# Token lists of the experts: placed and scattered chunk by chunk in the first stage, and a last head with 17 whole units

**Profile.** One profiled execution on the slowest core, in us unless ns is written; L12 is line 12 of the kernel. 1 busy time (PEld: TensorE's weight loads), 2 busy tenths in 40 slices (PEclk: granted clock), 3 DMA queues, 4 the chain that ended last, 5 costly groups with the idle time before them and its releaser, 6 DMA issues. The chain is left out here.

```text
span 1974.4 us, 38992 instructions
## 1 busy us (share of the span) xinstructions
PE 1898.4 (96%) x8656; PEld 1426.6 (72%) x8657; DVE 1506.4 (76%) x3466; ACT 1396.2 (71%) x2728; POOL 1351.1 (68%) x1183
## 2 busy tenths in 40 slices
PE   6999999999999999999999999999998889999997
PEld 5787877676767777777777776777756667887876
DVE  5464566888989989899898898998967875666664
ACT  4233323898999989999999899998973235555554
POOL 4111113888988989889889898898947726666664
PEclk9999999999999999999999999999999999999998
DMA  8577758242342422423324233242226766656654
GB/s 265 195 256 259 272 180 283 74 115 63 73 103 61 98 78 63 113 62 86 90 62 114 62 76 101 62 105 70 65 68 192 234 217 102 107 101 105 105 100 66
DMA packets 119241, 242.13 MB, mean 123 GB/s; under 512 B 17632, under 2 KB 54368, under 8 KB 112896
## 3 DMA queue, kind: packets, MB, share of 16 engines
q1 hardware_dynamic: 101120, 205.84, 35.9%
q0 software_dynamic: 18080, 35.81, 10.5%
HBM read 139.28 MB, written 104.21 MB: 123 GB/s over the span
## 5 line engine op out<-in xcount | busy, mean ns | idle before, releaser
L1173 POOL TENSOR_TENSOR probs_lo<-probs,probs_hi 128x512 fp32r<-128x512 f32 x781 | 984.4, 1290 | 160.0 <-ACT probs L1208 158.3
L1207 ACT ACTIVATE probs_hi<-s_ps 128x512 fp32r<-128x512 f32 x905 | 601.6, 665 | 85.8 <-DVE s_ps L1280 81.6
L1208 ACT ACTIVATE probs<-s_ps 128x512 f32<-128x512 f32 x964 | 613.0, 669 | 9.8 <-DVE s_ps L1280 6.4
L1259 DVE TENSOR_REDUCE m_part<-m_ps 128x1 f32<-128x512 f32 x744 | 491.2, 685 | 9.2 <-PE m_ps L1500 5.6
L1516 PE MATMUL s_ps<-q_st,k_st 100*128 100x512 f32 (+3 forms) x880 | 328.1, 413 | 15.5 <-ACT probs L1208 11.7
L1500 PE MATMUL m_ps<-k_st,q_st 98*128 98x512 f32 (+2 forms) x840 | 282.0, 377 | 0.5 <-DVE m_part L1256 0.5
L1535 PE MATMUL o_ps<-probs_hi,v_split 128*96 128x512 f32 (+3 forms) x720 | 268.1, 382 | 1.7 <-POOL probs_lo L1173 1.7
L1256 DVE CUSTOM_DVE_ANT_0 m_ps<-m_ps,mask_row 128x128 f32<-128x128 f32 x496 | 242.0, 498 | 24.0 <-PE m_ps L1500 17.7
L1536 PE MATMUL o_ps<-probs_lo,v_split 128*96 128x512 f32 (+3 forms) x720 | 259.9, 364 | 0.0
L1516 PEld LDWEIGHTS s_ps<-q_st,k_st 100*128 100x128 f32 x880 | 161.8, 190 | 101.4 <-ACT probs L1208 37.7
L621 POOL TENSOR_TENSOR v_rows<-v_raw,v_rows 128x512 fp32r<-128x512 f32 x32 | 41.2, 1291 | 229.2 <-ACT v_rows L677 229.2
(11 more groups left out here) (236 smaller groups left out, 3638.8 us busy)
## 6 DMA issues: line engine op xcount, KB each, us to landing
v_d<-v_rows SPq DMA_DIRECT2D x7, 3072.0 KB, 9.4
v_split<-v_d SPq DMA_DIRECT2D x22, 768.0 KB, 8.4
k_st<-k_hi_d SPq DMA_DIRECT2D x44, 256.0 KB
q_st<-q_hi_d SPq DMA_DIRECT2D x44, 256.0 KB
xn_d<-xs SPq DMA_DIRECT2D x8, 1024.0 KB, 11.8
q_hi_d<-qk_hi SPq DMA_DIRECT2D x32, 256.0 KB, 7.9
q_lo_d<-qk_lo SPq DMA_DIRECT2D x32, 256.0 KB, 7.8
k_hi_d<-qk_hi SPq DMA_DIRECT2D x32, 256.0 KB, 3.4
```

Of the source, the lines that this page charges most:

```text
L1173: nc.gpsimd.tensor_tensor(*low_operands(u), ALU.subtract).then_inc(lo_ready_pool, 1)
L1207: nc.scalar.activation(probs_hi[:, P_SLOT[u]], scores, ACT.Exp, scale=SCALE)
L1208: nc.scalar.activation(scores if kind == "Q" else probs[:, P_SLOT[u]], scores, ACT.Exp, scale=SCALE).then_inc(p_ready, 1)
L1259: V.tensor_reduce(top, scores, AX.X, ALU.max).then_inc(m_taken, 1)
```

**Old kernel.**

| what | value |
|---|---|
| time, median of 3 | 1976.3 us (1975.07 to 1978.12) |
| profiled execution | 1976.38 us |
| its span in the trace | 1974.4 us |
| PE busy | 1898.4 us (96%), 8656 matmul records |
| DVE / ACT / POOL busy | 1506.4 (76%) / 1396.2 (71%) / 1351.1 us (68%) |
| granted clock of PE, mean | 0.991 |

**Reference program.**

```python
def attention(x, Wq, bq, Wk, bk, Wv, bv, Wo, bo):      # x [2, 2048, 512], 16 heads of 32
    q, k, v = heads of x @ W + b
    scores = q @ k.T / sqrt(32) + alibi[head, key]     # causal mask
    ctx = softmax(scores) @ v
    return ctx @ Wo + bo

def experts(h, router_w, norm_w, gate_w, up_w, down_w): # 4096 tokens, 8 experts, top 2, F = 256
    xf = h * rsqrt(mean(h * h) + 1e-6)
    probs = softmax((norm_w * xf) @ router_w.T)
    topw, topi = top_k(probs, 2)
    topw = topw / sum(topw)
    cw = zeros([T, E]).at[arange(T)[:, None], topi].add(topw)
    a = silu(h @ gate_w[e]) * (h @ up_w[e])            # for every expert e
    return sum over e of (a @ down_w[e]) * cw[:, e] * 4

def reference(x, ...):                                 # float32 throughout
    xn = layernorm(x)
    return x + attention(xn, ...) + experts(xn, ...)
```

**Patch.** The one-hot rows, counts and positions of a chunk's tokens are now made in the first stage, right after its routing. VectorE makes them, with two float32 matmuls of 40 columns on TensorE for each chunk. GpSimd scatters the chunk's eight groups of 128 pairs there and then. Each expert has a region of 4096 entries of the list in DRAM, so a position needs no total of the later chunks; the regions are filled with blanks at the start by six transfers where one was. The totals known after the last chunk give the region's row of each of the 71 tiles. At the start of `attend` GpSimd fetches those rows of 128 pairs with one indirect DMA, and in the last head TensorE turns them into columns and a short chain on VectorE and ScalarE makes the shares from the difference of the two logits. The router's matmuls of a chunk move from behind its q and k tiles to between them. The last head now has 17 whole units (the even ones) and 17 split ones.

```diff
-LAST_WHOLE = [u for u in range(NS) if u not in (21, 23, 25, 27, 29, 30)]
+LAST_WHOLE = [u for u in range(NS) if u % 2 == 0]
...
-STEPS_PER_PAIR = 34
+LIST_ROWS = E * TT + P
+STEPS_PER_PAIR = 50
...
+        list_d = dram("list_d", [LIST_ROWS * P, 2], I32)
         v_d = dram("v_d", [B, H, P, QT * VS], F32)
...
+        def no_tokens():
+            for row in range(0, LIST_ROWS, NMT):
+                n = min(NMT, LIST_ROWS - row)
+                yield t["list_d"][row * P:(row + n) * P, :].rearrange("(p n) o -> p (n o)", p=P), t["no_pairs"][:, 0:2 * n]
...
-                             (t["list_d"].rearrange("(p n) o -> p (n o)", p=P), t["no_pairs"]),
+                             (pairs[:, :, :, :].rearrange("p a k c -> p (a k c)"), t["token_pairs"]),
+                             *no_tokens(),
...
+            def list_tokens(c, par):
+                pool.wait_ge(pos_ready, c + 1)
+                pool.sem_inc(held, 1)
+                for j in range(TPC):
+                    for n in range(TOP_K):
+                        at = TOP_K * j + n
+                        nc.gpsimd.indirect_dma_start(
+                            out=t["list_d"], out_offset=bass.IndirectOffsetOnAxis(ap=pos[par][:, at:at + 1], axis=0),
+                            in_=chunk_pairs[par][:, j, n, :], in_offset=None).then_inc(listed, 16)
+                pool.wait_ge(listed, 16 * TPC * TOP_K * (c + 1))
+                pool.sem_inc(pairs_used, 1)
             pool.sem_inc(v_low_ready, TPC)
             with nc.gpsimd.Fori(0, NCH // 2 - 1) as i:
                 for par in range(2):
                     for j in range(TPC):
                         v_low(2 * i + par, par, j)
+                    list_tokens(2 * i + par, par)
             for j in range(TPC):
                 v_low(NCH - 2, 0, j)
+            list_tokens(NCH - 2, 0)
             pool.wait_ge(pj_ready, NJ * (NCH - 1) + 1)
             for p in range(2):
                 pool.wait_ge(xn_stored[p], 16 * NCH // 2)
             for r in range(1, HEADS_RING):
                 ones(r)
+            list_tokens(NCH - 1, 1)
             for j in range(TPC):
                 v_low(NCH - 1, 1, j)
...
+                step(nc.vector.tensor_copy(first_p[:, :], pairs[:, 0, 0, 0:1]))
+                step(nc.vector.tensor_scalar(first_p[:, :], first_p[:, :], float(P), None, ALU.mult))
+            def choose(c, par):
+                step(nc.vector.tensor_copy(idx_f[:, :, :], best_at[:, :, 0:TOP_K]))
+                step(nc.vector.tensor_tensor(hot[:, :, :, :].rearrange("p j k e -> p (j k) e"),
+                                             idx_f[:, :, :].rearrange("p j k -> p (j k)").unsqueeze(2).to_broadcast([P, TPC * TOP_K, E]),
+                                             numbers.unsqueeze(1).to_broadcast([P, TPC * TOP_K, E]), ALU.is_equal))
+                step(nc.vector.tensor_tensor(both[:, 0:TPC], hot[:, :, 0], hot[:, :, 1], ALU.add))
+                for j in range(TPC):
+                    last = nc.vector.tensor_tensor(ahead_of[:, j + 1], ahead_of[:, j], both[:, j], ALU.add)
+                    if j < TPC - 1:
+                        step(last)
+                last.then_inc(hot_ready, 1)
+                dve.wait_ge(pairs_used, c + 1)
+                nc.vector.tensor_copy(chunk_pairs[par][:, :, :, 0], pairs[:, bass.ds(TPC * c, TPC), :, 0])
+                for n in range(TOP_K):
+                    nc.vector.tensor_tensor(chunk_pairs[par][:, :, n, 1].bitcast(F32), best[:, :, 1 - n], best[:, :, n], ALU.subtract)
+            def positions(c, par, last=False):
+                dve.wait_ge(hot_ready, c + 1)
+                dve.wait_ge(counted, c + 1)
+                if last:
+                    nc.vector.tensor_scalar(padded_i[:, :], pr[:, HOT:HOT + E], float(P - 1), None, ALU.add)
+                step(nc.vector.tensor_tensor(base[:, :, :], pr[:, 0:HOT].rearrange("p (j e) -> p j e", j=TPC),
+                                             regions[:, :].unsqueeze(1).to_broadcast([P, TPC, E]), ALU.add))
+                nc.vector.tensor_copy(ahead_of[:, 0], ahead_of[:, TPC]).then_inc(ranked, 1)
+                for n in range(TOP_K):
+                    ins = nc.vector.tensor_tensor(hot[:, :, n], hot[:, :, n], base[:, :, :], ALU.mult)
+                step(ins)
+                step(nc.vector.tensor_reduce(pos_f[:, :], hot[:, :, :, :].rearrange("p j k e -> p (j k) e"), AX.X, ALU.add))
+                nc.vector.tensor_copy(pos[par][:, :], pos_f[:, :]).then_inc(pos_ready, 1)
...
+            def tiles_of_experts():
+                shift = P.bit_length() - 1
+                step(nc.vector.tensor_scalar(padded_i[:, :], padded_i[:, :], shift, shift, ALU.logical_shift_right,
+                                             ALU.logical_shift_left))
+                step(nc.vector.tensor_copy(padded[:, :], padded_i[:, :]))
+                step(nc.vector.tensor_tensor_scan(ends_e[:, :], t["ones"][:, 0:E], padded[:, :], 0.0, ALU.mult, ALU.add))
+                yield
+                nc.vector.tensor_scalar(passed_p[:, :], ends_e[:, :], first_p[:, 0:1], None, ALU.is_le)
+                step(nc.vector.tensor_scalar(padded[:, :], padded[:, :], -1.0, float(T), ALU.mult, ALU.add))
+                step(nc.vector.tensor_tensor(passed_p[:, :], passed_p[:, :], padded[:, :], ALU.mult))
+                step(nc.vector.tensor_reduce(row_f[:, :], passed_p[:, :], AX.X, ALU.add))
+                yield
+                step(nc.vector.tensor_tensor(row_f[:, :], row_f[:, :], first_p[:, :], ALU.add))
+                step(nc.vector.tensor_copy(row_at[:, :], row_f[:, :]))
+                nc.vector.tensor_scalar(row_at[:, :], row_at[:, :], shift, None, ALU.logical_shift_right).then_inc(rows_placed, 1)
+                yield
+                dve.wait_ge(al_stored, 32)
+                step(nc.vector.tensor_tensor(passed[:, :, :], firsts.unsqueeze(2).to_broadcast([1, NMT + 1, E]),
+                                             ends_e[0:1, :].unsqueeze(1).to_broadcast([1, NMT + 1, E]), ALU.is_ge))
+                yield
+                step(nc.vector.tensor_reduce(te_f[:, :], passed[:, :, :], AX.X, ALU.add))
+                nc.vector.tensor_scalar(t["tile_expert"][:, :], te_f[:, :], float(E - 1), None, ALU.min)
+                yield
+                add_from = t["add_after"]
+                nc.vector.memset(opens[:, 0:1], 1.0)
+                nc.vector.tensor_tensor(opens[:, 1:], te_f[:, 1:], te_f[:, 0:NMT], ALU.not_equal)
+                nc.vector.tensor_scalar(past[:, :], te_f[:, :], float(E), None, ALU.is_ge)
+                step(nc.vector.tensor_scalar(add_from[:, :], firsts, float(P), 0.0, ALU.subtract, ALU.max))
+                yield
+                step(nc.vector.tensor_tensor(opens[:, :], opens[:, :], past[:, :], ALU.is_gt))
+                step(nc.vector.tensor_scalar(add_from[:, :], add_from[:, :], 8, 4, ALU.logical_shift_right, ALU.logical_shift_left))
+                yield
+                step(nc.vector.tensor_copy(past[:, :], add_from[:, :]))
+                step(nc.vector.tensor_scalar(opens[:, :], opens[:, :], 16.0, None, ALU.mult))
+                yield
+                step(nc.vector.tensor_tensor(opens[:, :], opens[:, :], past[:, :], ALU.add))
+                nc.vector.tensor_copy(add_from[:, :], opens[:, :]).then_inc(rows_placed, 1)
+            row_at = t["row_at"]
             dve.sem_inc(xl_ready, 2)
...
+                routed = 0 if last else G
+                pieces = tiles_of_experts() if last else None
                 if ahead:
                     norm_stats(c + 1, 1 - par)
                 for g in range(2 * G):
...
                         mean_square(c + 1)
                     if ahead and g == G:
                         router_scale(c + 1, 1 - par)
-                    if last and g == G:
+                    if g == routed:
                         take_rows(c)
-                    if last and g == G + 3:
+                    if g == routed + 2:
                         route(c, par)
-                if not last:
-                    take_rows(c)
+                        choose(c, par)
+                    if last and g == G + 1:
+                        positions(c, par, last=True)
+                    if last and g > G + 1:
+                        next(pieces)
                 for j in range(TPC):
+                    if last:
+                        next(pieces)
                     beside(2 * G + j)
                     if last and j == 1:
                         fold_maxima()
                     if last and j == TPC - 1:
                         maxima_rows()
                     keep_values(c, j)
-                if not last:
-                    route(c, par)
+                    if not last and j == 1:
+                        positions(c, par)
+                if last:
+                    for _ in pieces:
+                        pass
             start = step.n
...
                 pe.wait_ge(rw_ready, 1)
-                pe.wait_ge(r_used, c + 1)
```

(177 more changed lines are left out.)

85 lines of the change are left out of this document (11 added, 74 removed).

**Estimate beforehand.** TensorE was taken to bound where the change acts; terms of -2, -3.2, -0.8, +3.2 and +1 sum to -1.8 us, with perhaps 1 us more from less VectorE work in the last head: 1973.5 us, between 1966 and 1982 us.

**After the run.** Slower: a run takes 6.1% more time than it did.

The changed kernel takes 2095.9 us (median) against 1975.9 us before: a ratio of 1.0609, 95% interval 1.0594 to 1.0623. It is slower by 120 us. The profiled execution has a span of 2098.1 us, 123.7 us more than before.

What follows compares the result with a forecast made beforehand.

Steps and rivals of the forecast that it cites:

- The step that failed is the first: The 64 scatters: mostly off TensorE's path, though costing GpSimd 68.7 us; fewer small writes give back only 2 us.
- the sum: Whole kernel: -2 - 3.2 - 0.8 + 3.2 + 1 = -1.8 us, plus perhaps 1 us gained in the last head.
- the strongest way to a slower kernel: First stage: VectorE's chain delays TensorE 1 us a chunk, first head starts late, 1983 us; chance of slower 0.22.
- The term of the last head: Last head: eleven fewer whole units, about 1.04 us whole against 0.75 us split, save 3.2 us.
- The counting matmuls: First stage, TensorE: two added 40-column float32 matmuls a chunk cost 0.4 us a chunk, 3.2 us for eight.
- the 2 us of the sum: TensorE's waits behind the old scatters, on context's high part and gathered rows: fewer small writes give back 2 us.

**Why the prediction was wrong.**

The forecast was 1973.5 us, within 1966 to 1982; the kernel takes 2095.9 us.

The main cause is the scatters' addresses. In the new list the pairs of one expert lie 8 bytes apart. Scattered beside the first stage's large stores, such pairs hold those stores up: eight scatters of 128 pairs per chunk, added to the kernel before with the load of the token pairs moved to the start for them and nothing else changed, took it from 1976.9 to 2064.6 us (ratio 1.0447). With the same pairs 256 bytes apart it took 1984.2 us (ratio 1.0034). The first stage ends where the first head starts, and between these two that is 83.6 us apart (423.6 and 340.0 us); in the changed kernel itself, scattering the pairs 256 bytes apart brings it forward by 73.7 us (454.6 to 380.9), and leaving the scatters out by 92.9 us.

The step that failed is the first: the 64 scatters were called off the path, because the kernel before showed them as 68.7 us of GpSimd's time that hardly anything waited for, and at their new place beside the first stage's stores they got no term in the sum, only 2 us of gain at the old one. Two things in that reading did not carry over. There, the pairs lay 568 bytes apart and landed in 4.2 us; in the new layout they land in 12.0 us (median of 64). And the neighbours differ: in the first stage SyncE stores a chunk's normalised rows and the first q tile, and waits for the rows' store before it issues the other stores of q and k. The median landing of the rows' store went from 11.6 to 24.0 us, SyncE issued nothing meanwhile, ScalarE's waits for q's buffers rose from 57.3 to 150.2 us, and TensorE waited 85.0 us for logit rows. The Trainium skill, page "DMA: Bandwidth & Descriptors", section "Anatomy of one DMA — SWDGE (gpsimd) path", says of transfers issued by GpSimd that the semaphore fires only once the last byte is confirmed in the target memory. This store is issued by SyncE, and the trace shows the like for it: in one chunk it lands in 30.6 us, and the load of x that waits for it is issued 30.7 us after it, at 98.95 us.

The lower clock adds to the loss. In the first stage the mean granted clock was 0.87 after and 0.99 before, between the levels of 1.2 and 2.4 GHz. After the idle time of 18.0 us at the logit rows TensorE started again at the lower level: four of its 512-column records took 2.06 us together, and 1.08 us a few microseconds later. How many of the 118.8 us that makes was not isolated. An estimate: with the scatters left out, TensorE is busy for 323.4 us of the stage at a mean of 0.98, with them for 339.1 us at 0.87, so the lower clock makes about 16 us of the 92.9 us.

What the prediction named as the strongest way to a slower kernel has the right wait, TensorE on the turned logits, with the wrong cause and size: 1 us a chunk from VectorE's chain, where 85.0 us were measured, or 12 us in each of seven waits. The order of the router's work alone, in the kernel before, makes 10.9 us of such waits, starts the first head 7.0 us late and costs 0.33%. The wait is where the held-up stores show; with the old order and neighbouring scatters much of the same loss shows as 52.6 us of waits on the low part of the turned rows instead.

The term of the last head, 3.2 us less for eleven fewer whole units, failed in sign. In the changed kernel the stretch from the last maxima to the first projection takes 54.4 us against 52.5: TensorE is busy for less of it (46.1 us against 48.6), but its waits on ScalarE's probabilities rise from 2.3 to 4.5 us and those on GpSimd's low parts from 1.7 to 3.0 us. That ScalarE's second activation for each split unit makes these waits was not tested by itself. With only the whole units changed in the kernel before, the kernel is 0.30% slower (0.13 to 0.46) and the stretch takes 58.1 us; the waits on the probabilities are 7.8 us there, of which 4.7 us stand behind VectorE, which still places the tokens. The term's size was read off mean lengths of records that overlap: the rows have 33.5 us of busy time for 80 records of whole units and 29.5 us for 80 of split ones, so 0.84 and 0.74 us a unit and 1.1 us for eleven. One of the lengths was also misread, 364 for 367 ns, which leaves the sum as it is.

The counting matmuls were sized rightly: in one chunk the first starts at 56.07 us and the next tile's matmul at 56.44 us, 0.37 us a chunk against 0.4 in the sum. The third stage gave back more than the 2 us of the sum: it is 7.5 us shorter, with waits on the context's high part of 5.6 us instead of 9.9. That this comes from the absent scatters was not tested alone.

Open is the rest of the first stage. Without scatters it still ends 25.9 us late. The order alone makes 7.0 us, the counting matmuls 3.0 us by the trace (8 x 0.37). Some 16 us are left for VectorE's added chain, its meeting with the order, and the five more fills of the list; no run parts them, but the traces say where they arise. The store of the first chunk's values is issued at 66.35 us without scatters and at 66.33 us with the order alone (62.28 before), so up to there the fills and the new chain cost next to nothing beyond the order. From there to the store of the seventh chunk's the kernel without scatters falls another 14.1 us behind the one with the order alone, 3.0 us of it or less by the counting, and in the last chunk, up to the first head, another 4.8 us; there the change also moves the router forward and places the tiles beside the maxima.

From the first scores to the last maxima the heads take 1113.1 us against 1102.2 before. At their start GpSimd fetches the lists, and its first low part begins 10.2 us after the first scores instead of 2.6 us; that this makes the 10.9 us was only argued. With the fetch kept and the scatters left out the same stretch takes 1108.0 us, and with neighbouring scatters added to the kernel before 1101.0 us. So the scatters by themselves do not lengthen it; these are single traces, and those of the other kernels without the fetch reach 1105.7 us.

**What to carry to other kernels.**

A scatter of small pairs has to be priced by where its elements land and by what it does to the transfers in flight beside it, not by the issuing engine's time alone. A sorted or appended list puts neighbours next to each other; before such scatters are moved beside large stores, add them there alone with an extra target, once dense and once spaced. And look at what an in-order queue waits for: one store that lands 12 us late stops all the stores behind it.

**What the runs showed of the hardware.**

Indirect writes of 8 bytes to neighbouring addresses of DRAM slowed the stores of another queue about twofold while they were in flight. The stores of values took 18.1 us to landing in the kernel before with neighbouring scatters and 19.3 us in the changed kernel, against 9.6 and 10.8 us with scatters 256 bytes apart and 9.4 us with none. The scatters' own queue (q0) does not show it: in the changed kernel its packets take 0.8% of the DMA engines' time between 60 and 110 us, and those of the queue of plain transfers (q1) 80.1%, with less moved (packets, MB, share):

```profile
q1 hardware_dynamic: 4442, 7.66, 80.1%
q0 software_dynamic: 256, 0.01, 0.8%
```

In the same stretch before, that queue moved more in less time:

```profile
q1 hardware_dynamic: 7498, 12.61, 73.0%
```

Only 8 and 256 bytes of distance were tried beside these stores; where between them the effect ends, and whether it lies in the DMA engines or in the memory, stays open. The Trainium skill, page "DMA: Bandwidth & Descriptors", section "Latency and other measured facts", has another case in which the addresses alone set the rate of a transfer: copies whose rows lie 4 or 8 MiB apart run at about half the rate of those whose rows lie 512 KiB apart. No run here shows that case; here the slow end is the dense one.
